# First step of graph attention: four level sums moved ahead of and between ScalarE's weight copies

## What was changed

In the first step ScalarE took all four sums of tile `f + 1` at the end of frame `f`, behind the copies and the high splits of that frame. Now they stand where the second step has them: two ahead of the copies of groups 0 and 1, one ahead of groups 2 and 3, one ahead of groups 4 and 5. The high splits stay behind groups 2 and 3 and behind group 6. Nothing else moves, and no work is added or left out.

```diff
                     def ahead(k):
-                        if s == 1 and new:
+                        if new:
                             for n in ((0, 1), (2,), (3,), ())[k]:
                                 last = sum_above(s, nxt, n)
                                 if n == K - 1:
                                     last.then_inc(sums_ready, 1)
...
                         for k in range(4):
                             ahead(k)
                             between(k)
-                    if s == 0 and new:
-                        for k in range(K):
-                            last = sum_above(s, nxt, k)
-                        last.then_inc(sums_ready, 1)
                     if s == 1 and new:
                         sums_near(f + 1, nxt)
```

## The computation

```python
def _adj_from_feats(Xa, W1, W2, W3):
    logits = (Xa @ W1) @ W2 @ (Xa @ W3).T
    idx = jnp.argsort(-logits, axis=1)
    vals = jnp.take_along_axis(logits, idx, axis=1)
    csum = jnp.cumsum(jax.nn.softmax(vals, axis=1), axis=1)
    k_i = jnp.sum(csum < 0.9, axis=1) + 1          # how many are kept
    ...                                            # keep the k_i largest of each row
    return jax.nn.softmax(masked, axis=1)

for s in range(2):
    A = _adj_from_feats(Xa, W1, W2, W3)
    Xf = Rf @ Xf           # Rf: adjacency over its row sums
    Xb = Rb @ Xb           # Rb: adjacency over its column sums
    Xa = A @ Xa
    Z = Z + (Xf @ U1[s] + Xb @ U2[s] + Xa @ U3[s])
```

## The kernel as it stood

| | |
|---|---|
| median of 3 runs | 3469.14 us |
| profiled execution, its own time | 3471.13 us |
| span of the profile | 3469.0 us |
| PE busy | 2716.7 us (78%) |
| DVE busy | 2470.9 us (71%) |
| ACT busy | 1867.8 us (54%) |
| POOL busy | 533.5 us (15%) |
| one sum (L681), x104 for each of two buffers | 3068 ns |
| one weight copy (L635) | 543 ns from `acc`, 591 ns from `acc_x` |
| one high split (L608) from `a` | 1589 ns |
| POOL column addition (L503), x52 | 3721 ns, 575.0 us idle before it, most of it behind DVEq L874 |

### One profiled run, no edit

One profiled execution on the slowest core, in us unless ns is written; L12 is line 12 of the kernel. 1 busy time (PEld: TensorE's weight loads), 2 busy tenths in 40 slices (PEclk: granted clock), 3 DMA queues, 4 the chain that ended last, 5 costly groups with the idle time before them and its releaser, 6 DMA issues.

```text
span 3469.0 us, 61950 instructions
## 1 busy us (share of the span) xinstructions
PE 2716.7 (78%) x19762; PEld 1979.0 (57%) x19762; DVE 2470.9 (71%) x6454; ACT 1867.8 (54%) x1823; POOL 533.5 (15%) x1210
## 2 busy tenths in 40 slices
PE   0667888888873628988888888889229999899899
PEld 0345666666662215555555555555228888788788
DVE  4477777777774468888888888886367777677555
ACT  1567777777761367766676677673012222333333
POOL 0133332323330012112211211221000000000000
PEclk9979999899996759999999999999669999999999
DMA  4123232322322002222222222223403333454565
GB/s 144 40 81 124 86 118 99 105 108 96 111 74 80 7 3 71 70 73 68 63 72 72 65 73 64 72 73 93 138 10 120 121 124 118 142 169 162 167 216 168
DMA packets 205964, 334.81 MB, mean 97 GB/s; under 512 B 93697, under 2 KB 152577, under 8 KB 205825
## 3 DMA queue, kind: packets, MB, share of 16 engines
q1 hardware_dynamic: 205824, 333.30, 29.8%
HBM read 241.24 MB, written 61.34 MB: 87 GB/s over the span
## 4 chain that ended last, share of the span: by engine, by line
issue 37%; PE 27%; DVE 13%; POOLq 9%; DVEq 6%; POOL 4%; ACT 1%; DMA 1%; SPq 1%; ACTq 0%
PE acc L1501 3%; PE acc L1502 3%; PE acc L1503 3%; PE acc_z L1501 3%; PE acc_z L1502 3%; PE acc_z L1503 3%; DVEq L1068 3%; DVE cand L978 3%; POOL wide L503 3%; POOLq L524 2%; DVE late L972 1%; DVE pb L972 1%; DVE a_l L801 1%; PE acc L1506 1%; PE acc L1507 1%
## 5 line engine op out<-in xcount | busy, mean ns | idle before, releaser
L1501 PE MATMUL acc<-m0h,a_h 128*128 128x257 f16 (+1 forms) x1352 | 377.9, 280 | 122.9 <-DVE m0l L1236 121.5
L635 ACT ACTIVATE pt<-acc 128x512 f16<-128x512 f32 (+1 forms) x416 | 225.8, 543 | 354.7 <-PE acc L1432 208.0
L1455 PE MATMUL acc_p<-m0h,pt 128*128 128x257 f16 x1352 | 378.8, 280 | 0.5 <-ACTq L647 0.5
L1457 PE MATMUL acc_p<-m0h,pt 128*128 128x257 f16 x1352 | 376.3, 278 | 0.0
L1503 PE MATMUL acc<-m0h,a_l 128*128 128x257 f16 (+1 forms) x1352 | 376.1, 278 | 0.0
L1502 PE MATMUL acc<-m0l,a_h 128*128 128x256 f16 x1352 | 375.2, 278 | 0.0
L1456 PE MATMUL acc_p<-m0l,pt 128*128 128x256 f16 x1352 | 374.4, 277 | 0.0
L1501 PE MATMUL acc<-wide,a_h 128*128 128x512 f16 (+1 forms) x1014 | 366.9, 362 | 8.2 <-DVE wide L1299 8.2
L1502 PE MATMUL acc<-wide,a_h 128*128 128x512 f16 (+1 forms) x1014 | 365.6, 361 | 0.0
L1503 PE MATMUL acc<-wide,a_l 128*128 128x512 f16 (+1 forms) x1014 | 362.7, 358 | 0.0
L681 ACT ACTIVATE dump<-e,minus_one 128x3327 f16<-128x3327 f32 x104 | 319.1, 3068 | 5.9 <-issue 1.9
(11 more groups left out here) (318 smaller groups left out, 6820.0 us busy)
## 6 DMA issues: line engine op xcount, KB each, us to landing
a<-adj_t SPq DMA_DIRECT2D x104, 832.0 KB, 4.5
e<-adj_t SPq DMA_DIRECT2D x52, 832.0 KB, 4.5
da_h<-a_h SPq DMA_DIRECT2D x52, 416.0 KB, 2.5
da_l<-a_l SPq DMA_DIRECT2D x52, 416.0 KB, 3.2
a_h<-da_h SPq DMA_DIRECT2D x52, 416.0 KB, 3.3
a_l<-da_l SPq DMA_DIRECT2D x52, 416.0 KB, 3.9
a<-adj_n SPq DMA_DIRECT2D x26, 832.0 KB, 4.6
e<-adj_n SPq DMA_DIRECT2D x26, 832.0 KB, 4.7
```

The lines of the kernel that those rows point to most:

```text
L635: act.activation(pt[:, half, 4 * g:4 * g + blocks(g), :].rearrange("p t c -> p (t c)"), wt[g % 2][:, 0:w], ACT.Copy, scale=SCALE_P).then_i ...
L1455: mm(acc_p[:, 0:D + 1], ph, m0h[:, kt, 0:D + 1], start=kt == 0, stop=False)
L1457: last = mm(acc_p[:, 0:D + 1], pl, m0h[:, kt, 0:D + 1], start=False, stop=kt == T - 1)
L1501: mm(acc[:, 0:width], wh, mh, start=(pass_no > 1 and kt == 0), stop=False)
```

## Expected

The prediction took a VectorE and GpSimd chain as the bound, 34.2 us a frame, with ScalarE off it. 24 x 5.8 = 139 us plus a few us for the clock, about 143 us, gave 3612 us, range 3555 to 3665 us.

## Measured

The edit cost 4.5% of the run time.

The changed kernel takes 3623.84 us (median of four runs, 3621.63 to 3626.55), against 3469.52 us before (median of four runs): a ratio of 1.0453, with a 95% interval of 1.044 to 1.0466. That is 154 us slower. The profiled execution took 3624.24 us.

What follows compares the result with a forecast made beforehand.

Steps and rivals of the forecast that it cites:

- Earlier sums bring the guess forward by nothing: First step: ScalarE's last sum ends at 747.2, GpSimd's column addition at 748.6, and only then can the guess start.
- The second split has a slack of 4.7 us: Second high split would end near 744.8; VectorE was ready for it at 739.03, and about 5.8 us are left.
- Sums between the groups hide about 2.5 us: ScalarE's copies: about 5 us pass in waits for TensorE; sums between the groups should hide about 2.5 us.
- the 5.8 forecast: Loss per frame left after the slack: low split, settling and next logits all move by about 5.8 us.
- TensorE's clock costs a few tenths of a microsecond per frame: TensorE idles longer ahead of the first copies and may partly run at its lower clock; a few us in all.
- The attention product moves as much and ends when VectorE is ready: TensorE's attention product follows the last copy, ends about when VectorE is ready for the next logits; counted once.
- 24 frames: Frames 1 to 24 have both copies and sums, so the loss is 24 x 5.8 = 139 us.
- the forecast 143 us: Whole-kernel loss: 139 us from the frames and a few us for TensorE's clock, together about 143 us.

## Afterwards

### Why the prediction was right in the main, and which term was off

The measured outcome is 154 us slower (3469.52 to 3623.84 us, ratio 1.0453). The main cause: the four sums (12.9 us a frame) now stand ahead of the weight copies and of the second high split, and two things wait at the end of those, VectorE's low split and TensorE's attention product. VectorE got a new wait of 7.2 us per frame for the high split, and the 23 frames between the exponentials of tiles 2 and 25 grew from 34.15 to 40.95 us each, 156.6 us in all. Either wait alone is enough. With the copies at their old place and only the split behind the sums the kernel took 3609.28 us; with the changed order and VectorE's wait for the split removed it took 3630.38 us; with both waits removed it took 3454.17 us, below the 3465.56 us of the kernel before.

Point by point:

- *Earlier sums bring the guess forward by nothing, since GpSimd's column addition holds it.* Right. In the changed kernel the sums were done long ahead, and VectorE still waited 3.2 us a frame for the guess. With the guess put ahead of the addition that wait vanished, and the time stayed at 3625.64 us, because the wait for the split grew by as much.
- *The second split has a slack of 4.7 us, and what exceeds it counts in full.* Right in kind, with a slack that was a little too small. Over the 23 frames 16.1 us lay between the split's end and the next exponential before, and 10.2 us after, so 5.9 us were used up (5.0 us in the frame from which the forecast was made). With two sums ahead and two behind the kernel took 3504.83 us, 39 us more than before, where a cost in proportion to the sums would be 77 us; there too 5.9 us were free.
- *Sums between the groups hide about 2.5 us of the 5 us that ScalarE waits for TensorE among its copies.* Wrong: this is the term that was mis-sized. Over the 23 frames these waits fell only from 96.9 to 91.3 us (46.9 + 31.4 + 2.6 + 16.0 before, 40.1 + 35.2 + 16.0 after), 0.24 us a frame, and the second split came not 10.4 but 12.7 us later (30.7 against 18.1 us behind the exponential's start). There are two reasons. The forecast took one frame with 5.2 us of idle time for all of them, while 11 of the 23 had only 3.4 us of waits for TensorE. And what the sums hid came back in other places: the wait ahead of the second pair of groups, 1.55 us a frame, is gone, but the wait for the last group, whose turn follows the subtractions of the pair before it, grew from 0.61 to 1.53 us, and the waits for subtractions grew by 0.4 us. In one frame the nine matmuls between those subtractions and the last turn took 1.93 us at a granted clock of 0.50, behind a wait of 3.31 us for ScalarE; before, they took 0.99 us at 1.00. With two sums ahead and two behind, the waits even grew, from 4.2 to 5.3 us a frame. The loss per frame was 12.7 - 5.9 = 6.8 us in place of the 5.8 forecast: the missing 2.3 us and the larger slack partly cancelled, which is luck.
- *TensorE's clock costs a few tenths of a microsecond per frame.* No run shows this size by itself. What the traces show is the 0.9 us by which the wait for the last group grew, and that is part of the term above; the frames before paid for the lower clock as well, in 12 of 23. The granted clock over the frames fell from 0.93 to 0.83, with 0.72 in the 6.6 us ahead of the first copies, in which TensorE ran no matmul; four turns behind them took 0.85 us at 0.50, in place of the 0.44 us of an undisturbed group. The 2.4 and 1.2 GHz of the granted clock's two levels fit that factor of two. The Trainium skill, in "TensorE: Matmul & The Clock Gate", section "What's actually happening", names the same two levels and ties the lower one to an idle engine; the trace agrees, in that the lower one follows the 8.4 us wait. As a main cause the clock behind that wait is out: with two sums ahead the same 8.4 us wait stood, and the kernel lost 39 us in all; with only the split late that wait was gone, and it lost 143 us.
- *The attention product moves as much and ends when VectorE is ready, so it counts once.* Right: in the frame shown TensorE's logits were ready at 774.1 us and VectorE came for them at 774.2 us. That it came out so close is luck. Alone, the wait for the late split made frames of 40.3 us and the wait for the late copies frames of 41.0 us, against 40.95 us for both together; that is why taking off one wait gave nothing back.
- *24 frames.* Of the gaps between exponentials 23 grew. The 24th frame with both copies and sums has no further exponential behind its own, and what follows there did not get longer. 23 x 6.8 = 156.6 us came out near the forecast 143 us: the larger loss per frame was partly cancelled by the smaller count.

### What to carry to other kernels

When work is moved forward on an engine that runs in order, everything behind it in that engine's program becomes later. So ask of each thing that is now behind it who waits for it and how much slack it has, before asking what the moved work gains; here the gain was zero, because the consumer of the sums waited for another engine, and the slack was 5.9 us of 12.9. Read such a slack, and the waits that the moved work is to hide, from several frames: here two kinds of frame stood side by side, with 5.0 and 3.4 us of waits. When two ways to the next frame end within 0.1 us of each other, removing one shows nothing: test each alone, and then both.

### What the runs showed of the hardware that was not expected

- Where TensorE's lower clock fell changed from frame to frame, in the kernel before already. In 12 of its 23 frames ScalarE's last copy was done 16.5 to 16.6 us after the exponential's start (granted clock 0.89 from the first copy to the second split's end in the three such frames read); in the other 11 it was done after 14.9 us (1.00 in the one read). Ahead of one of the fast frames the 512-column logits began with a matmul of 0.61 us, behind 3.37 us of idle time; ahead of the slow one that follows, with one of 0.39 us, behind 1.71 us. With only the split late, TensorE idled 9.73 us ahead of the logits, which then took 0.61 to 0.63 us, and the copies were done after 14.9 us in all 23 frames. In this kernel the lower clock cost ScalarE's copies 1.7 us where it fell on the turns that they wait for.
- The four sums did not get longer where they ran beside other work: 3068 ns before and 3067 ns after on average over both steps, and 3.05 to 3.07 us in the frame shown. The Trainium skill, in "ScalarE: Activation LUTs", section "What ACT_TABLE_LOAD costs", puts an ACTIVATE with a pointer bias at about 280 ns plus 0.833 ns per element; by that the estimate for 3327 elements is 3051 ns, and the trace agrees within 1%.
